# Turning softmax inverses into rows: four narrow fp32 matmuls on a broadcast column in place of a copied matrix and its transpose

**Profile.** One profiled execution on the slowest core, in us unless ns is written; L12 is line 12 of the kernel. 1 busy time (PEld: TensorE's weight loads), 2 busy tenths in 40 slices (PEclk: granted clock), 3 DMA queues, 4 the chain that ended last, 5 costly groups with the idle time before them and its releaser, 6 DMA issues.

```text
span 284.5 us, 4595 instructions; the slowest of 8 cores (277.8 to 284.5 us)
## 1 busy us (share of the span) xinstructions
PE 243.5 (86%) x1656; PEld 193.7 (68%) x1656; DVE 187.8 (66%) x401; ACT 160.0 (56%) x349; POOL 110.9 (39%) x152
## 2 busy tenths in 40 slices
PE   0199997779697879995979699989998999999996
PEld 0187984556466558893756467658896999979795
DVE  2679548796878803857787877834899668643332
ACT  2291863785869832553686749864754457472320
POOL 0099699941000091097502901084036505070000
PEclk9999999998999959999599979999999999999999
DMA  6946864442000104003220040003008473100002
GB/s 128 317 187 176 288 238 151 150 130 91 2 0 2 41 33 150 0 0 151 76 108 2 1 150 0 0 2 130 18 2 295 147 259 134 55 0 0 2 0 74
DMA packets 5205, 26.26 MB, mean 92 GB/s; under 512 B 704, under 2 KB 960, under 8 KB 2496
## 3 DMA queue, kind: packets, MB, share of 16 engines
q1 hardware_dynamic: 5184, 25.98, 27.3%
HBM read 25.46 MB, written 0.52 MB: 91 GB/s over the span
## 4 chain that ended last, share of the span: by engine, by line
PE 65%; DVE 20%; issue 6%; ACT 4%; DMA 3%; SPq 0%; DVEq 0%; ACTq 0%
PE ps L843 14%; PE ps L829 10%; PE ps L895 7%; PE ps L1009 7%; PE ps L1020 7%; DVE tile L645 6%; PE ps L920 6%; DVE ps L634 5%; PE ps L884 5%; DMA xh<-in_x 3%; DVE w L700 2%; PE ps L1060 2%; PE ps L1072 2%; PE ps L1041 2%; DVE xT L586 2%
## 5 line engine op out<-in xcount | busy, mean ns | idle before, releaser
L292 POOL TENSOR_TENSOR w<-staged,w 128x256 fp32r<-128x256 f32 x100 | 78.8, 830 | 66.9 <-ACT w L397 54.7
L634 DVE SCALAR_TENSOR_TENSOR ps<-ps,mask 128x512 f32<-128x512 f32 x64 | 42.9, 694 | 16.2 <-PE ps L884 16.2
L443 ACT ACTIVATE tile<-tile,least 128x512 f32<-128x512 f32 x64 | 45.9, 720 | 12.3 <-DVE least L645 12.3
L456 ACT ACTIVATE pT<-ps 128x512 f32<-128x512 f32 x64 | 37.6, 597 | 22.8 <-PE ps L895 22.6
L895 PE MATMUL ps<-ident,tile 128*128 128x128 f32 x256 | 41.6, 298 | 3.2 <-ACT pT L456 3.2
L895 PEld LDWEIGHTS ps<-ident,tile 128*128 128x128 f32 x256 | 32.0, 152 | 16.4 <-issue 6.9
L645 DVE CUSTOM_DVE_ANT_0 tile<-ps,away 128x512 f32<-128x512 f32 x64 | 42.5, 682 | 0.0
L829 PE MATMUL ps<-enc,w 128*128 128x512 f32 x96 | 33.0, 455 | 2.8 <-DVE keys L594 1.5
L397 ACT ACTIVATE w<-staged 128x512 fp32r<-128x512 f32 x52 | 28.4, 620 | 7.7 <-PE ps L843 3.2
L315 POOL CAST queries<-scaled 128x256 fp32r<-128x256 f32 x6 | 2.4, 397 | 73.5 <-DVE scaled L679 73.5
L884 PE MATMUL ps<-keys,queries 32*128 32x512 f32 x192 | 16.2, 441 | 13.4 <-DVE least L645 13.4
(11 more groups left out here) (84 smaller groups left out, 338.6 us busy)
## 6 DMA issues: line engine op xcount, KB each, us to landing
staged<-in_weights SPq DMA_DIRECT2D x20, 1024.0 KB, 5.1
staged<-in_enc SPq DMA_DIRECT2D x1, 1024.0 KB, 8.3
bias_out<-in_rows SPq DMA_DIRECT2D x3, 256.0 KB, 5.7
xr<-in_x SPq DMA_DIRECT2D x2, 256.0 KB, 3.7
xh<-in_x SPq DMA_DIRECT2D x2, 256.0 KB, 7.6
bias_v<-in_rows SPq DMA_DIRECT2D x2, 256.0 KB, 9.4
mask<-in_mask_self SPq DMA_DIRECT2D x1, 512.0 KB, 9.2
mask<-in_mask_cross SPq DMA_DIRECT2D x1, 512.0 KB, 3.2
```

Of the source, the lines that this page charges most:

```text
L292: last = pool.tensor_tensor(block_part(n, LO)[:, c, first:first + PIECE], staged[:, n % STAGES, c, first:first + PIECE], block_part(n, HI) ...
L443: act.activation(tile[:, u % TILES], tile[:, u % TILES], ACT.Exp, scale=-1.0, bias=least[:, u % TILES:u % TILES + 1], accum_out=rowsum[:, ...
L456: act.activation(pT[:, head % P_HEADS, :, t * P:(t + 1) * P], turn_bank(u).rearrange("p (k q) -> p k q", k=KT), ACT.Copy).then_inc(taken, 1)
L634: dve.scalar_tensor_tensor(score_bank(u) if j < KEPT else tile[:, u % TILES], score_bank(u), -float(HD) ** -0.5, mask[:, t], ALU.mult, ALU ...
```

**Starting point.**

| | us |
|---|---|
| time, median of 3 runs | 285.65 |
| lowest and highest run | 282.17, 285.7 |
| span of the profiled execution, slowest core | 284.5 |
| spans of its 8 cores | 277.8 to 284.5 |
| TensorE (PE) busy | 243.5 (86%) |
| VectorE (DVE) busy | 187.8 (66%) |
| ScalarE (ACT) busy | 160.0 (56%) |
| the chain that ended last, by engine | PE 65%, DVE 20%, issue 6%, ACT 4%, DMA 3% |

**Computes.**

```python
def attention(q, k, v, mask):
    scores = jnp.einsum('bhqd,bhkd->bhqk', q, k) / jnp.sqrt(jnp.float32(HD))
    scores = scores * mask - 10000.0 * (1.0 - mask)
    probs = jax.nn.softmax(scores, axis=-1)
    return jnp.einsum('bhqk,bhkd->bhqd', probs, v)
...
ctx = merge_heads(attention(split_heads(q), split_heads(k), split_heads(v), ltor_mask))
attn_out = ctx @ w_ao + b_ao
x = hidden_states + attn_out
```

**Modification.** The tile spread and its semaphore go. The wait of the reciprocal for the last reader of its buffer is now on scale_turned. For each query tile and each head of the group TensorE loads one column of the inverse, broadcast to 32 columns, as the stationary operand, and multiplies it with the identity into that head's 32 partitions of scale_bank: four matmuls a query tile, eight a group, 64 in the kernel.

```diff
-INV_AT, SPREAD_AT, SCALE_AT, PV_AT, SCALE_TAKE_AT, CTX_AT, ROUND_AT, REST_AT = 2, 2, 3, 5, 3, 7, 7, 10
+INV_AT, SCALE_AT, PV_AT, SCALE_TAKE_AT, CTX_AT, ROUND_AT, REST_AT = 2, 3, 5, 3, 7, 7, 10
...
-        spread = sb("spread", [P, QT, GH, HD])
...
                         dve.wait_ge(probs, which * UNITS + (g + 1) * GROUP)
                         if which * G + g:
-                            dve.wait_ge(spread_done, which * G + g)
+                            dve.wait_ge(scale_turned, which * G + g)
                         dve.reciprocal(inv[:], rowsum[:, g % 2]).then_inc(inv_done, 1)
-                    g = tail_group(i, SPREAD_AT)
-                    if g is not None:
-
-                        dve.wait_ge(inv_done, which * G + g + 1)
-                        if which * G + g:
-                            dve.wait_ge(scale_turned, which * G + g)
-                        dve.tensor_copy(spread[:].rearrange("p t j d -> p (t j) d"),
-                                        inv[:].rearrange("p t j -> p (t j)").unsqueeze(2)
-                                        .broadcast_to([P, QT * GH, HD])).then_inc(spread_done, 1)
...
             def turn_scales(which, g):
-                pe.wait_ge(spread_done, which * G + g + 1)
+                pe.wait_ge(inv_done, which * G + g + 1)
                 if which * G + g:
 
                     pe.wait_ge(ctx_done, which * G + g)
                 for t in range(QT):
-                    mm = pe.transpose(scale_bank[:, t * P:(t + 1) * P], spread[:, t].rearrange("p j d -> p (j d)"),
-                                      ident[:])
+                    for j in range(GH):
+                        mm = pe.matmul(scale_bank[j * HD:(j + 1) * HD, t * P:(t + 1) * P],
+                                       inv[:, t, j:j + 1].broadcast_to([P, HD]), ident[:], start=True, stop=True)
                 mm.then_inc(scale_turned, 1)
```

More of the change, by code:

```diff
@@ L230, in build @@
         turned, taken = sem("turned"), sem("taken")
-        inv_done, spread_done, scale_turned, scale_done = (sem(n) for n in ("inv_done", "spread_done", "scale_turned",
-                                                                            "scale_done"))
+        inv_done, scale_turned, scale_done = (sem(n) for n in ("inv_done", "scale_turned", "scale_done"))
         ctx_made, ctx_done, ctx_hi, ctx_lo = (sem(n) for n in ("ctx_made", "ctx_done", "ctx_hi", "ctx_lo"))
```

**Predicted.** The prediction took a loop through VectorE, TensorE and ScalarE to bound the kernel where the change acts. Removing the copy gains 1.4 us and the narrow matmuls cost 0.4 us, so -1.0 us gives 284.6 us, range 281.8 to 287.0 us.

**After the run.** Change in run time: -2.5%.

The kernel after takes 277.9 us (median of 4 runs, 277.4 to 289.7) where the kernel before took 285.7 us beside it (median of 4, 282.2 to 286.0). The ratio is 0.9745, with a 95% interval of 0.970 to 0.979.

The account below looks back on a forecast made before the run.

Parts of the forecast that it names:

- That VectorE bounds the end of a group, and the copy lies on its line: At a group's end VectorE has no idle time from reciprocal through copy to next mask operation; TensorE's scores waited 0.71 us.
- That the copy is worth 0.25 us a group in eight groups, counted at two thirds, 1.4 us in all: Between reciprocal's end and next mask operation, removing the copy saves 0.25 us a group, at most 2.0 us, counted as 1.4.
- that the last group of each attention has no scores behind it: At each attention's last group no scores follow; one reason to count about two thirds of the 2.0 us.
- The discount for ScalarE's small slack: At group ends ScalarE's exponential had only 0.23 us of slack behind VectorE; another reason for counting about two thirds.
- That the narrow matmuls overlap and cost about 0.4 us in all: On TensorE at group ends, 64 narrow matmuls replacing 16 transposes add at most 0.1 us a group, half exposed, 0.4 in all.
- The 0.23 to 0.46 us foreseen for a group: Time of a group's eight narrow matmuls, scaled from the contexts' 32 matmuls at 58 ns each; the transpose pair took 0.38.
- -1.4 + 0.4 = -1.0 us: Whole kernel: 1.4 us gained by removing VectorE's copy, 0.4 us lost to TensorE's narrow matmuls, giving 284.6 us.
- the stated range: Forecast range of the kernel's time, 281.8 to 287.0 us, said to cover the spread of the kernel's own times.
- The other side, 290 us if the matmuls ran one after another: At group ends eight matmuls without overlap take 1.5 us instead of 0.38, giving about 290 us; slower by over 2%: 0.05.
- faster by over 2%: Outcome for the whole kernel given a chance of 0.02, against 0.93 for a time within 2%.

**Why the prediction was wrong.**

The measured gain has two main causes of about equal size. VectorE's line at the ends of groups became shorter, and TensorE ran for less time at half clock. With the copy removed and the two transposes kept, the kernel took 279.1 us; with the copy kept and the narrow matmuls in place of the transposes, 282.2 us; with both changes, 277.9 us; with neither, about 285 us. Compared at equal clock (each core's span brought to a granted clock of 0.99 by a fit over the cores of all runs), taking out the copy shortens a core by 2.7 us (277.0 to 274.3). The rest is TensorE's clock, whose mean rose from 0.974 to 0.990: at the fitted 1.77 us a hundredth that is 2.8 us of the mean core's span. Together they make the 5.5 us by which the mean span fell. The slowest core also stood closer to the mean, 1.6 us above it where it was 3.1 us; with fewer falls to half clock the cores differ less, which fits, and was not tested apart. These are the 7.0 us by which the mean time fell, from 284.7 to 277.7 us.

**That VectorE bounds the end of a group, and the copy lies on its line.** Right. With the copy put back into the kernel after and read by nobody, the whole direct gain was gone (276.9 us at equal clock), though TensorE got its inverses as early as in the kernel after.

**That the copy is worth 0.25 us a group in eight groups, counted at two thirds, 1.4 us in all.** Right in mechanism, too small in size: measured 2.7 us. The 0.25 us ran from the reciprocal's end to the start of the next mask operation. Without a copy that waits for the reciprocal, the mask operation does not wait for the reciprocal's end either: it starts 0.12 us after the reciprocal's start, where it stood 0.45 us after it. So the saving is 0.33 us a group. It is made in six groups and not in eight: that the last group of each attention has no scores behind it was rightly discounted. 6 x 0.33 = 2.0 us. The profile of the kernel before held another part, a copy of 937 ns beside a median of 294: on five of eight cores one copy delayed the mask operation by 0.65 us more, 0.4 us in the mean. Together that is 2.4 us, at the lower end of what was measured at equal clock (2.4 to 3.0 us). The discount for ScalarE's small slack was not borne out.

**That the narrow matmuls overlap and cost about 0.4 us in all.** The overlap is there: 16 instructions of 0.27 us each pass in 0.64 us. The 0.23 to 0.46 us foreseen for a group took the 32 instructions of the contexts for 32 matmuls. The program writes 16 there, and each shows as two instructions. Eight matmuls are 16 instructions, and at 58 ns or half of it each they would be 0.46 to 0.93 us; they took 40 ns each. And yet the exposed cost was nil within about 0.4 us: with these matmuls reading the copy, a core at equal clock took 276.9 us against 277.0. The Trainium skill, TensorE: Matmul & The Clock Gate, section "Part 3: Packing small matmuls — row/col tiling", says that matmuls placed on different tiles of the array run concurrently. The trace agrees: these 16 instructions, four strips with 128 columns streamed by each, took 0.64 us, while with two plain matmuls over the full width in their place four instructions with the same 128 columns took 0.71 us.

**The step that failed: the clock was no term of the sum.** The sum, "-1.4 + 0.4 = -1.0 us", took all durations at one clock, without a reason. What the runs showed in its place is 2.8 us of the mean core's span and most likely the 1.5 us by which the slowest core came nearer to the mean. The direct part alone, 2.7 us, would have led from 284.7 to 282.0 us, still within the stated range. The profile before held the sign: its clock row had slices of 0.5, 0.5 and 0.7, and cores at 0.981 and 0.982 ran 277.8 us beside cores at 0.958 to 0.964 with 281 to 284.5 us. Every change at the groups' ends, whether it shortened TensorE's wait or filled part of it, brought the clock to 0.985 to 0.987, and both together to 0.990. Even making each transpose of the copied matrix four times, pure additional work, raised it to 0.987 and brought the kernel to 281.1 us.

**The other side, 290 us if the matmuls ran one after another.** It did not come about, and the case had no counterpart on the faster side: the range ended at 281.8 us, and faster by over 2% had a chance of 0.02. The spread between cores of the same execution alone was 6.7 us.

What stays open is why the clock holds. Four edits added work to TensorE without shortening the span at equal clock, and one shortened the span without adding work; all five raised the clock to 0.985 to 0.987. So neither is necessary, and how a few tenths of a microsecond do it is not shown: that the edits only shift TensorE's waits in time is a rival that no run excludes. At the end of self attention TensorE was no busier after than before (1.84 and 2.24 of 4.00 us) and its clock did not fall. Open, too, are whether a plain matmul counts for more than a transpose of the same length, why one copy took 0.94 us, and why the clock falls near 131 us, at the start of cross attention, on seven or eight cores of every kernel. Eight transposes at each attention's end took away the falls at 99 us and raised the mean clock to 0.982, but cost 0.7 us at equal clock, and the kernel's time did not change beyond the noise (ratio 0.998, 0.994 to 1.002). Work that buys a higher clock has to cost less than the clock gives back.

**What to carry to other kernels.**

Read the granted clock of every core before a sum is made. Where cores of one execution differ in clock and span alike, and the clock falls behind a wait of TensorE, a small saving or a little more work at that wait can be worth more than its own length: here a direct saving of 2.6 us, from the copy alone, came with 4.6 us of the mean core's span. Give that case a term and a chance. On an engine without idle time at the place, count a removed instruction from the start of the one before it to the start of the one after it, since the wait between dependent instructions goes with it; count only the places where something waits behind it, and look at the longest instance beside the median. Before a row of instructions is scaled to another shape, count how many of them one written matmul makes. And a copy made only to lay out a column for TensorE can be left to the matmul: a broadcast column as the stationary operand did the same here at no exposed cost that could be measured.

**What the runs showed of the hardware.**

- Added transposes went with less time at half clock. Four times the transposes of the scales raised the mean clock from 0.974 (30 runs) to 0.987 (4 runs); with eight at the end of self attention it was 0.982 (10 runs), and in the profiled execution no core had a fall near 99 us, where all eight had one. The Trainium skill, TensorE: Matmul & The Clock Gate, section "Part 4: PE-mode transpose", says that the full clock does not engage for transposes. These two runs show otherwise for transposes between matmuls, and here the measurement decides.
- A hundredth of mean clock was worth 1.77 us of a span of about 280 us, where proportion alone would give 2.8 us: as if TensorE set the pace in about 0.6 of the stretches at half clock. That reading is worked out, not shown.
- A plain fp32 matmul shows as two instructions, a transpose as one: two wide matmuls were four records in 0.71 us, two transposes in the first group two records in 0.44 us.
- VectorE started an independent mask operation 0.12 us after the start of a reciprocal that lasts 0.20 us. With a copy that waits for the reciprocal in between, it started 0.44 us after it.
- VectorE's copy of 128x256 elements took 0.29 us in the first group and 0.94 to 0.96 us in one group on five of eight cores in the kernel before. GpSimd was busy at that place both on a core where it took 0.96 us and on one where it took 0.29 us, so that alone is not the cause.
